# Cross-attention and expert layer: another split of the row maxima over the thirds of a batch, and two key-remainder steps of VectorE at other places

**Profiler page.** The page is one execution under the profiler, slowest core; times in us unless marked ns, Lnnn a source line. Parts: engine busy times, 40 slices in busy tenths (PEclk is TensorE's granted clock), DMA queues, the critical chain, the costliest instruction groups (busy, mean ns, idle before and its releaser), DMA issues.

```text
span 853.0 us, 29936 instructions
## 1 busy us (share of the span) xinstructions
PE 800.5 (94%) x10221; PEld 680.2 (80%) x10221; DVE 676.5 (79%) x1322; ACT 552.7 (65%) x1116; POOL 434.7 (51%) x692
## 2 busy tenths in 40 slices
PE   4789999999999999999999999999999999999987
PEld 2468888888888888888888888888888888888875
DVE  5777778888787888788778888787888888778845
ACT  3347667676676766767666676676666766666663
POOL 6855455665444656644455555444656644455000
PEclk9889999999999999999999999999999999999999
DMA  7565666555655655565555546655555556555101
GB/s 169 137 157 124 154 147 152 132 129 139 152 124 136 155 142 131 126 151 143 132 145 145 136 108 157 152 128 144 145 143 129 129 148 150 127 134 119 37 3 43
DMA packets 59487, 112.11 MB, mean 131 GB/s; under 512 B 20258, under 2 KB 43172, under 8 KB 59460
## 3 DMA queue, kind: packets, MB, share of 16 engines
q1 hardware_dynamic: 47172, 100.72, 48.3%
q0 software_dynamic: 12288, 11.03, 5.2%
HBM read 26.02 MB, written 0.92 MB: 32 GB/s over the span
## 4 chain that ended last, share of the span: by engine, by line
PE 86%; DVE 6%; issue 3%; ACT 3%; DMA 1%; SPq 0%; ACTq 0%; DVEq 0%
PE ps L467 20%; PE ps L498 19%; PE ps L513 19%; PE ps L455 10%; PE ps L428 5%; DVE k_lo L869 3%; PE ps L443 2%; PE ps L444 2%; PE ps L446 2%; DVE mx L851 2%; ACT probs L668 2%; PE ps L522 2%; PE ps L613 1%; DMA ctx_rows<-in_ctx_dram 1%; PE ps L621 1%
## 5 line engine op out<-in xcount | busy, mean ns | idle before, releaser
L851 DVE TENSOR_REDUCE mx<-ps 112x1 f32<-112x500 f32 x768 | 473.1, 672 | 50.2 <-PE ps L467 43.4
L668 ACT ACTIVATE probs<-ps 125x448 f32<-125x448 f32 x768 | 376.0, 545 | 198.5 <-PE ps L498 197.4
L467 PE MATMUL ps<-k_pack,q_mx 96*112 96x500 f32 x768 | 319.8, 418 | 2.6 <-DVE mx L851 1.4
L498 PEld LDWEIGHTS ps<-q_pack,k_pack 128*125 128x125 f32 x1536 | 266.8, 188 | 45.1 <-ACT probs L668 12.3
L498 PE MATMUL ps<-q_pack,k_pack 128*125 128x224 f32 x1536 | 290.2, 279 | 7.5 <-ACT probs L668 7.4
L356 POOL DMA_DIRECT2D q_mx<-q_diag x384 | 189.1, 500 | 7.0 <-issue 6.4
L513 PE MATMUL ps<-probs,v_ext 125*32 125x112 f32 (+1 forms) x6144 | 167.1, 261 | 0.0
L467 PEld LDWEIGHTS ps<-k_pack,q_mx 96*112 96x112 f32 x768 | 135.7, 177 | 28.5 <-issue 18.7
L513 PEld LDWEIGHTS ps<-probs,v_ext 125*32 125x32 f32 (+1 forms) x6144 | 142.7, 104 | 19.3 <-issue 15.1
L332 POOL CAST q_pack<-q_mx 96x896 fp32r<-96x896 f32 x32 | 29.7, 927 | 226.2 <-PE ps L498 222.1
L320 POOL TENSOR_TENSOR c_lo<-ctx_t,c_hi 128x500 fp32r<-128x500 f32 x93 | 117.0, 1258 | 17.1 <-POOL c_hi L317 17.1
(11 more groups left out here) (86 smaller groups left out, 470.5 us busy)
## 6 DMA issues: line engine op xcount, KB each, us to landing
k_pack<-k_hi SPq DMA_DIRECT2D x256, 125.0 KB, 2.4
ctx_rows<-in_ctx_dram SPq DMA_DIRECT2D x32, 672.0 KB
k_pack<-k_lo SPq DMA_DIRECT2D x128, 125.0 KB, 2.4
k_pack<-k_hi SPq DMA_DIRECT2D x256, 62.5 KB, 2.0
q_mx<-q_diag POOLq DMA_DIRECT2D x384, 28.0 KB, 1.7
k_pack<-k_lo SPq DMA_DIRECT2D x128, 62.5 KB, 2.0
ctx_rows<-in_ctx_dram SPq DMA_DIRECT2D x32, 78.0 KB
x_sb<-in_x_dram SPq DMA_DIRECT2D x1, 896.0 KB, 5.7
```

Of the source, the lines that this page charges most:

```text
L467: mm(ps[0:PC, X_BANK[n % len(X_BANK)], 0:UC], q_mx[:, b1_.par, p // 2, PC * (p % 2):PC * (p % 2) + PC], k_pack[0:3 * R, b1_.par, p // 2, U ...
L498: last = mm(ps[0:KP, banks[n % len(banks)], GC * g:GC * g + GC], k_pack[:, b.par, 2 * half + g, KP * t:KP * t + KP], q_pack[:, b.par, 2 * ...
L668: nc.scalar.activation(probs[0:KP, 2 * (t % RING) + half], ps[0:KP, score_banks(b)[n % len(score_banks(b))], 0:HALF], ACT.Exp, scale=SCALE ...
L851: vec.tensor_reduce(mx[:, n % PAIRS, n // PAIRS:n // PAIRS + 1], ps[0:PC, X_BANK[n % len(X_BANK)], 0:UC], AX.X, ALU.max).then_inc(max_redu ...
```

**Starting point.**

- time, median of 3: 855.6 us (854.2 to 856.95)
- profiled execution: 854.71 us, span 853.0 us, mean granted TensorE clock 0.99
- TensorE matmul (PE) busy: 800.5 us, 94%
- VectorE (DVE) busy: 676.5 us, 79%
- ScalarE (ACT) busy: 552.7 us, 65%
- GpSimd (POOL) busy: 434.7 us, 51%
- chain that ended last: PE 86%, DVE 6%, issue 3%, ACT 3%, DMA 1%
- DVE on that chain: k_lo (L869) 3%, mx (L851) 2%
- `reduce_max` (L851): 768 times, mean 672 ns
- `store_k_lo` (L869): 96 times, mean 730 ns

**Computes.**

```python
B, SQ, SK, D, HEADS, DH = 32, 56, 1500, 128, 16, 8
k = split_heads(ctx @ Wk + bk)
v = split_heads(ctx @ Wv + bv)
q = split_heads(layernorm(x) @ Wq + bq)
attn = softmax(einsum('bhqd,bhkd->bhqk', q, k) / sqrt(DH))
x = x + merge_heads(einsum('bhqk,bhkd->bhqd', attn, v)) @ Wo + bo
x = x + relu(layernorm(x) @ W1[1] + b1[1]) @ W2[1] + b2[1]   # the gate picks expert 1
```

**Modification.** Slot 1 gets an eleventh maximum, at the place "middle" (just ahead of the key projection of the third unit), and slot 2 loses the one at place 3. Over the thirds 9, 10, 5 become 9, 11, 4. On VectorE the second key remainder goes ahead of maximum 8 of slot 1 (counted from 0) instead of 7, so it comes right behind the new "middle" maximum; the third goes ahead of the last maximum of slot 1 (number 10, place "late") instead of ahead of the first of slot 2. No instruction is added or removed.

```diff
     MX_PLACES = (1, "sums", "attend", 2, 3, "early", 4, 5, "middle", 6, 7, "late")
-    MX_COUNTS = ((0, 0, 0, 1, 1, 1, 1, 1, 1, 1, 1, 1), (1, 0, 1, 1, 1, 1, 1, 1, 0, 1, 1, 1),
-                 (1, 1, 1, 1, 1, 0, 0, 0, 0, 0, 0, 0))
+    MX_COUNTS = ((0, 0, 0, 1, 1, 1, 1, 1, 1, 1, 1, 1), (1, 0, 1, 1, 1, 1, 1, 1, 1, 1, 1, 1),
+                 (1, 1, 1, 1, 0, 0, 0, 0, 0, 0, 0, 0))
     MX_FIRST = [sum(sum(c) for c in MX_COUNTS[:s]) for s in range(SLOTS + 1)]
     assert MX_FIRST[-1] == MX
-    K_LO_AT = {(1, 2): 0, (1, 7): 1, (LAST, 0): 2}
+    K_LO_AT = {(1, 2): 0, (1, 8): 1, (1, 10): 2}
```

**Forecast.** TensorE was taken as the bound, with its turn_sums wait removed; a net 0.2 us a step over 29 steps gave 5.8 us, cut to 4 us: 851.6 us predicted, range 848.5 to 857.0.

**Effect.** The kernel now needs 0.67% less time.

The changed kernel takes 850.23 us (median of 4, 849.16 to 850.6), the kernel before 855.99 us (median of 4 on both occasions together). The ratio is 0.9933, 95% interval 0.9914 to 0.9952: 5.8 us or 0.67% faster. The profiled execution has a span of 847.4 us, against 853.0 us before; the mean granted clock is 0.99 in both.

A forecast was written before the change was run, and what follows sets the result against it.

The forecast's parts named there:

- The bound: TensorE bounds the kernel; the change acts on its wait at turn_sums for the third key remainder, 16.3 us in 29 steps.
- The one wait that returns in nearly every step.: TensorE's wait at turn_sums for the third key remainder, 0.56 us a step, taken as its only wait recurring so often.
- The new wait at the value projection.: Second remainder ends at 410.33 instead of 409.74; the value product starts at about 410.46, a new wait of 0.4 us.
- The wait that replaces that of `turn_sums`.: Last maximum ahead of the products with the probabilities needs the late maximum reduced, near 412.75; products start 413.24, not 413.22.
- What is won behind the products.: Behind the products with the probabilities, one maximum less is to be issued: 0.22 us.
- The size.: Net gain 0.2 us a step, 5.8 us over 29 steps, of which about two thirds, 4 us, were kept.
- The deduction: Only about two thirds of the 5.8 us kept, giving 4 us, since two waits are now tight.
- The strongest way to the other side: New waits at value product and late maximum's bank each 0.15 us longer; step grows 0.1 us, to about 858.5 us.

**Why the prediction was right.**

The main cause: VectorE now computes the third key remainder ahead of the middle third's last maximum, not behind it. With that remainder moved alone, and the split of the maxima left as it was, the kernel took 839.07 us, 2.1% less than the 857.8 us of the kernel before beside it; with the whole change but this remainder put back it took 866.76 us, 1.3% more. The maximum that was moved from the last third into the middle one takes most of the gain away again: together they give 0.67%, from 855.99 to 850.23 us. That price is there only beside the moved remainder. Moved alone, the maximum cost nothing (855.41 us, 0.28% less), since most of its 0.59 us on VectorE fell into an idle gap and the products of the last third started only 0.20 us later, which the 0.23 us behind them paid; with the remainder moved there is no gap left, they start 0.58 us later for it (7.66 and not 7.08 us behind the middle third's first maximum after its products), and only 0.23 us come back behind them.

- **The bound.** The prediction said that the wait of `turn_sums` for the third remainder, 16.3 us in 29 steps, is the one that the change acts on, and that it is there because VectorE's queue has no slack but a gap of 0.28 us ahead of the late maximum. In the trace after, this wait and this gap are both gone, and the time fell. But what was won at this wait was nearly all given to the wait behind it: of the 0.27 us of one step only 0.04 us are won ahead of the products of the last third, and 0.23 us behind them. The prediction had it so (0.02 us lost ahead, 0.22 us won behind); it did not say that the remainder by itself would win 0.62 us there and the maximum take it back. The Trainium skill ("TensorE: Matmul & The Clock Gate", the section "Architectural detail: the array is 16× 32×32, not 1× 128×128") says that VectorE takes its instructions strictly first in, first out. The traces agree: in the kernel before VectorE sat idle for 0.28 us ahead of the late maximum, though the input of the remainder next in line had been complete since 409.85 us, when ScalarE ended the high part of those keys; with the remainder ahead of that maximum in the program the gap is gone.
- **"The one wait that returns in nearly every step."** This reading of the list was wrong. The same list of the kernel before has a second wait of that kind, that of the scores (L498) for ScalarE's probabilities:

```profile
PE ps L498 <- ACT probs L668: 7.4, 31, 0.2
```

It grew to 13.5 us, from 0.24 to 0.43 us in the step shown, and the sum had no term for it. The sum behind the products came out all the same, because another wait shrank: that of the weight loads of `shift` (L474) for VectorE, from 8.3 us to 1.4 us.

- **The new wait at the value projection.** It was to start 4.94 us behind the middle third's first maximum after its products (410.46 against 405.52) instead of 4.34, since the second remainder comes one maximum later. Measured: 4.86 us. Most of the 0.08 us is the time from the remainder's end to TensorE's start: the prediction took 0.13 us, as at `turn_sums` before (412.52 to 412.65), and it was 0.06 us (408.44 to 408.50). The prediction did not count this wait as lost but went on to the next one, and this was right: with the second remainder put back alone this wait disappeared and the kernel took 850.77 us, 0.84% below the kernel before where the changed kernel was 0.67% below, and the two intervals overlap.
- **The wait that replaces that of `turn_sums`.** The last maximum ahead of the products now waits until the late maximum is reduced, so that the products would start at 413.24 instead of 413.22, 7.72 us behind the same origin. Measured: 7.66 us (before 7.70). The weight load of that maximum waits 0.17 us for VectorE's reduction, then comes the products' start:

```profile
410.89 0.17 PEld L467 LDWEIGHTS ps<-k_pack,q_mx 96*112 96x112 f32 x1 [0.17 <-DVE mx L851]
```

- **What is won behind the products.** One maximum less, 0.22 us; measured 0.23 us (7.17 to 6.94). With the maximum moved alone nearly this, 0.20 us, is paid back ahead of the products: 7.90 us instead of 7.70.
- **The size.** The sum was 0.2 us a step and 5.8 us in all, of which the prediction kept two thirds, 4 us, because two waits had become tight. The median fell by 5.76 us, to 850.23 us against the predicted 851.6. The deduction missed: neither of the two waits came out longer than worked out. A doubt without a row behind it belonged into the range, not into the sum. That the sum before the deduction meets the measured gain almost exactly is luck, though. The step became 0.24 us shorter and not 0.20 us (24.58 to 24.34 over eight steps), which makes 7.1 us over 29 steps (76.20 to 789.15 us before, 77.51 to 783.36 us after); what stands ahead of these steps became 1.3 us longer and what stands behind them 0.2 us, and the sum had neither.
- **What the sum left out.** Most of the loss in the opening is the work of the change. The first batch has no `turn_sums`, as there are no sums of an earlier batch, so there is no wait to take away and VectorE's queue only grows. From the first product of its middle third to that of its last third it was 8.48 us, and now it is 9.38 us:

```profile
60.69 1.74 PE L513 MATMUL ps<-probs,v_ext 125*32 125x112 f32 x64
...
69.17 1.74 PE L513 MATMUL ps<-probs,v_ext 125*32 125x112 f32 x64
```

```profile
61.33 1.74 PE L513 MATMUL ps<-probs,v_ext 125*32 125x112 f32 x64
...
70.71 1.74 PE L513 MATMUL ps<-probs,v_ext 125*32 125x112 f32 x64
```

With the second remainder put back it is 9.39 us, with either the third remainder or the maximum moved alone 8.75 and 8.74 us, and the granted clock from 60 to 78 us is 1.00 in the traces of before and after. So this 0.90 us goes with the order, and 0.23 us of it come back behind. The other 0.64 us are there already at the first product (60.69 and 61.33 us). That start lies between 60.69 and 61.62 us over the six traces and follows neither the order nor the granted clock of the stretch from 20 to 40 us (0.83 before, 0.66 after, and 0.91 in the trace with the latest start), and its cause stays open.
- **The strongest way to the other side**, the two new waits each 0.15 us longer than worked out, did not come: the two starts behind them are 0.08 and 0.06 us earlier than worked out.

Not explained is also why the kernel with the maximum moved alone was 0.28% faster, where its step is only 0.02 us shorter in the traces (24.56 against 24.58, some 0.6 us in all). Part of it goes with the granted clock, 0.986 in nine of the twelve runs of the kernel before and at least 0.988 in all of the other: among the runs with 0.990 or more the medians are 856.82 us (3 runs) and 855.31 us (7 runs).

**What to carry to other kernels.**

When one engine's queue is the limit ahead of a wait, work out for each waiting point how much of that queue must be done before it. An operation whose input has long been there belongs ahead of one whose input comes just in time, into the gap that the late input leaves; here this reordering of VectorE alone was worth 2.1%, without any work less. Once the gap is filled, whatever else is put ahead of the wait costs its full time. Judge the parts of a change one by one: this one joined a gain of 2.1% with a move that gave most of it back, and the sum alone looked like a modest success.

**What the runs showed of the hardware that was not expected.**

- The total of a recorded wait is no price. TensorE waited at `turn_sums` for the third remainder 16.3 us in the kernel before, 16.5 us with only the maximum moved and 16.4 us in the order that took 866.76 us, though their times differ by 1.3%. The instants of the timeline, counted from one fixed event, show the difference of the steps: the products of the last third start 7.70, 7.90 and 8.29 us behind it. The Trainium skill ("Perfetto Trace Analysis", the section "Tensor Engine Instruction (MATMUL, LD_WEIGHTS)") says that the end time of a TensorE instruction is a model and not a measurement. This fits what the rows show: in the changed kernel the value projection's start is 0.51 us behind that of the score ahead of it, where 0.22 us is usual, and the matmul rows have no idle time there; the wait stands with the weight loads.

```profile
407.99 0.37 PE L498 MATMUL ps<-q_pack,k_pack 128*125 128x224 f32 x2
408.50 1.14 PE L455 MATMUL ps<-wv_sb,ctx_t 128*125 128x128 f32 x8
```

The weight loads of the same products:

```profile
408.49 0.95 PEld L455 LDWEIGHTS ps<-wv_sb,ctx_t 128*125 128x125 f32 x8 [0.31 <-DVE k_lo L869]
```

- VectorE's reductions overlap at their ends. One is recorded with 670 ns, but in an unbroken row they start 0.59 us apart (six from 404.16 us in the changed kernel, the remainder behind them at 407.71 us). The sum of the prediction used that distance, and with 0.67 us it would have put the second remainder 0.5 us later than it came.
